# Routing and the step into the expert loop reordered in an attention and mixture-of-experts layer; masks with a sum, a fourth of the normalising on GpSimd, ones multiplied at the start

## The diff under test

Five things. VectorE's comparisons for `mask`, `diag` and `ge` become instructions that also write a sum that nothing reads. GpSimd normalises the last tile of each round from the third round on, and also takes VectorE's subtractions of the maximum; pieces of exponentials and of gates are now the same five. Seven of the eight `offset` calls go into the expert loop, one in each of its first seven turns, and `betas` moves from GpSimd to ScalarE. In the transition the second table and its copy come earlier. TensorE multiplies ones, 18 times, ahead of the first rows.

```diff
+    WARM = 18
-    exp_pieces = [(0, 8), (8, 16), (16, 24), (24, 28), (28, 32)]
-    gate_pieces = [(0, 8), (8, 16), (16, 28), (28, 32)]
+    pieces = [(0, 8), (8, 16), (16, 24), (24, 28), (28, 32)]
+    def of_pool(t):
+        return t >= 2 * RB and t % RB == RB - 1
...
 # GpSimd
+            def normalise(r):
+                t = RB * r + RB - 1
+                pool.wait_ge(nb_ready, r + 1)
+                pool.tensor_scalar(xn[:, t, :], x_sb[:, t, :], rstd[:, t:t + 1], nb[:, t:t + 1], ALU.mult, ALU.add).then_inc(xp_ready, 1)
             def less_max(k):
+                pool.tensor_tensor(topm[:, n, :], top[:, n, :], top[:, n, 0:1].to_broadcast([P, w, TOPK]), ALU.subtract).then_inc(topm_ready, 1)
                 pool.tensor_tensor(lg[:, n, :], lg[:, n, :], top[:, n, 0:1].to_broadcast([P, w, E]), ALU.subtract).then_inc(lgm_ready, 1)
...
+            normalise(7)
+            pool.wait_ge(s_vec, 16)
+            less_max(2)
             gates(0)
-            less_max(2)
-            offset(2)
             gates(1)
             less_max(3)
-            offset(3)
+            offset(0)
             gates(2)
+            less_max(4)
             gates(3)
-            offset(4)
-            offset(5)
+            gates(4)
...
             for m in (M, 0, 1, 2, 3):
                 gather(0, m)
-            offset(6)
-            offset(7)
-            pool.tensor_copy(betas[:, :].rearrange("p (k d) -> p k d", d=D), beta_b.unsqueeze(1).to_broadcast([P, 8, D])).then_inc(betas_set, 1)
             for g in range(NG):
...
                 scatter(g, 1)
+                if g + 1 < NR:
+                    offset(g + 1)
 # ScalarE
-                for t in range(RB * r, RB * r + RB):
+                for t in range(RB * r, RB * r + RB - of_pool(RB * r + RB - 1)):
                     act.activation(xn[:, t, :], x_sb[:, t, :], ACT.Identity, scale=rstd[:, t:t + 1], bias=nb[:, t:t + 1]).then_inc(xn_ready, 1)
...
             cum_copy(NR - 1)
+            values_copy(0)
             load_silu()
             silu(('s', 4))
-            values_copy(0)
             silu(('s', 5))
+            narrow_copy(1)
             silu(('s', 6))
             out_copy(0)
             silu(('s', 7))
-            narrow_copy(1)
             first_copy(0)
 # VectorE
-                dve.tensor_scalar(mask[:, RB * r + 1:RB * r + RB + 1, :], left[:, :, :], LOW / 3, None, ALU.is_lt).then_inc(mask_ready, 1)
+                dve.tensor_scalar(mask[...].rearrange("p n e -> p (n e)"), left[:, :, :].rearrange("p n e -> p (n e)"),
+                                  LOW / 3, None, ALU.is_lt, ALU.add, accum_out=unused[:, r:r + 1]).then_inc(mask_ready, 1)
...
-                dve.tensor_scalar(ge[:, :], slot[:, :], base[:, q:q + 1], None, ALU.is_ge).then_inc(hot_step, 1)
+                dve.tensor_scalar(ge[:, :], slot[:, :], base[:, q:q + 1], None, ALU.is_ge, ALU.add, accum_out=unused[:, NR:NR + 1]).then_inc(hot_step, 1)
...
-            less_max(4)
             weights_of(2)
+            weights_of(3)
             own_counts()
-            weights_of(3)
+            features(0)
+            weights_of(4)
             table_hot(0)
-            features(0)
             narrow_copy(0)
             table_compare(0)
             table_tokens(0)
             shared_mul(4)
             heads(0)
+            table_hot(1)
+            shared_mul(5)
+            shared_add(4)
             qk_product(0)
             qk_sum(0)
-            shared_mul(5)
-            shared_add(4)
             qk_inverse(0)
             attention_scale(0)
+            table_compare(1)
+            table_tokens(1)
             shared_mul(6)
             shared_add(5)
-            table_hot(1)
             shared_mul(7)
             shared_add(6)
             attention_y(0)
-            table_compare(1)
-            table_tokens(1)
             shared_add(7)
 # TensorE
+            pe.wait_ge(ones_set, 1)
+            for k in range(WARM):
+                pe.matmul(bank[2][:, 0:P], ones[:, :], ones[:, :], start=True, stop=True)
             pe.wait_ge(s_ident, 16)
             rows_up(0)
...
+            values(0)
             shared_up(4)
-            values(0)
             table(0)
...
             shared_up(6)
+            table(1)
             shared_down(5)
...
             out_projection(0)
-            table(1)
             first_rows(0)
```

More of the change, by code:

```diff
@@ L37, in block_kernel @@
     assert NG == B and M * NT == P and P + REST == CAP and EARLY == 8
-    exp_pieces = [(0, 8), (8, 16), (16, 24), (24, 28), (28, 32)]
-    gate_pieces = [(0, 8), (8, 16), (16, 28), (28, 32)]
-    exps_before = [1, 2, 4, 5]
+    pieces = [(0, 8), (8, 16), (16, 24), (24, 28), (28, 32)]
     ups = [('s', s) for s in range(EARLY)]
@@ L74, in block_kernel, with normalised @@
     adds_to = {u: max(n, 1) % 2 for n, u in enumerate(scatters)}
+    def of_pool(t):
+        return t >= 2 * RB and t % RB == RB - 1
+    def normalised(end):
+        pools = sum(of_pool(t) for t in range(end))
+        return end - pools, pools
     QUAD = 4
@@ L147, in block_kernel @@
         thr, cnt, tok, hit = (sb(n, [P, M + 1]) for n in ("thr", "cnt", "tok", "hit"))
-        past = sb("past", [P, 1])
+        past, unused = sb("past", [P, 1]), sb("unused", [P, NR + 2])
         le = sb("le", [P, M + 1, P], fp16)
@@ L187, in block_kernel @@
         acc_set, pad_set, xn_out = [sem(f"acc_set{i}") for i in range(2)], sem("pad_set"), [sem(f"xn_out{r}") for r in range(NR)]
-        gw_out = [sem(f"gw_out{h}") for h in range(len(gate_pieces))]
+        gw_out = [sem(f"gw_out{h}") for h in range(len(pieces))]
         cum_out = [sem(f"cum_out{r}") for r in range(NR)]
@@ L200, in block_kernel @@
         brep_done, fold_done = sem("brep_done"), sem("fold_done")
-        stat_d, aggr_d, var_ready, rstd_ready, nb_ready, xn_ready, xb_ready = (sem(n) for n in
-            ("stat_d", "aggregated", "var_ready", "rstd_ready", "nb_ready", "xn_ready", "xb_ready"))
+        stat_d, aggr_d, var_ready, rstd_ready, nb_ready, xn_ready, xp_ready, xb_ready = (sem(n) for n in
+            ("stat_d", "aggregated", "var_ready", "rstd_ready", "nb_ready", "xn_ready", "xn_by_pool", "xb_ready"))
         top_ready, left_ready, mask_ready = sem("top_ready"), sem("left_ready"), sem("mask_ready")
@@ L238, in tiles, with wait_normalised @@
             return slice(RB * r, RB * r + RB)
+        def wait_normalised(engine, end):
+            by_act, by_pool = normalised(end)
+            engine.wait_ge(xn_ready, by_act)
+            at_least(engine, xp_ready, by_pool)
         def h_view(n, which, width):
@@ L297, in gates_store @@
                 sp.wait_ge(gw_ready, h + 1)
-                n = slice(*gate_pieces[h])
+                n = slice(*pieces[h])
                 sp.dma_start(xng_g[:, n, :], lg[:, n, :]).then_inc(gw_out[h], 16)
             for r in range(NR):
-                sp.wait_ge(xn_ready, RB * (r + 1))
+                wait_normalised(sp, RB * (r + 1))
                 sp.dma_start(xng_x[:, tiles(r), :], xn[:, tiles(r), :]).then_inc(xn_out[r], 16)
@@ L318, in _ @@
             cum_store(NR - 1)
-            gates_store(3)
+            for h in range(3, len(pieces)):
+                gates_store(h)
             for r in range(NR - 2, NR):
@@ L398, in gates @@
             def gates(h):
-                n = slice(*gate_pieces[h])
+                n = slice(*pieces[h])
                 w = n.stop - n.start
-                pool.wait_ge(ex_ready, exps_before[h])
+                pool.wait_ge(ex_ready, h + 1)
                 pool.wait_ge(wt_ready, h + 1)
@@ L405, in less_max @@
             def less_max(k):
-                n = slice(*exp_pieces[k])
+                n = slice(*pieces[k])
                 w = n.stop - n.start
                 pool.wait_ge(left_ready, n.stop)
+                pool.tensor_tensor(topm[:, n, :], top[:, n, :], top[:, n, 0:1].to_broadcast([P, w, TOPK]), ALU.subtract).then_inc(topm_ready, 1)
                 pool.tensor_tensor(lg[:, n, :], lg[:, n, :], top[:, n, 0:1].to_broadcast([P, w, E]), ALU.subtract).then_inc(lgm_ready, 1)
@@ L413, in _ @@
             row_rstd(2)
+            normalise(2)
             pool.wait_ge(step_set, 1)
@@ L416, in _ @@
                 pool.memset(step[:, i, :, 0:i], 0.0).then_inc(step_set, 1)
-            pool.memset(zeros[:, :], 0.0).then_inc(zeros_set, 1)
             clear(0)
             row_rstd(3)
+            normalise(3)
+            pool.memset(zeros[:, :], 0.0).then_inc(zeros_set, 1)
             clear(1)
@@ L423, in _ @@
             row_rstd(4)
+            normalise(4)
             clear(2)
@@ L427, in _ @@
                 pool.tensor_copy(brep[:, k, :], bcol[:, k:k + 1].to_broadcast([P, P])).then_inc(brep_done, 1)
+            row_rstd(5)
+            normalise(5)
             less_max(0)
-            row_rstd(5)
-            pool.wait_ge(s_vec, 16)
-            offset(0)
             row_rstd(6)
+            normalise(6)
             less_max(1)
             row_rstd(7)
-            offset(1)
```

(45 more changed lines are left out.)

## What the kernel has to compute

```python
xn = _layernorm(x)
x = x + attention(xn) + ffn(xn)
# attention, 16 sequences of 256 tokens, 16 heads of 8:
q, k = elu((xn @ Wq + bq) @ Wq2 + bq2) + 1, elu((xn @ Wk + bk) @ Wk2 + bk2) + 1
S = einsum('bhld,bhle->bhde', k, q)
out = einsum('bhmd,bhde->bhme', v, S) / ((q * k).sum(-1) + EPS_QK)
y = gamma * layernorm(xn + out @ Wo + bo) + beta
# feed forward: a shared expert on all tokens, and the routed ones
gates = softmax(xn @ wg.T)
w_topk, idx_topk = top_k(gates, 8);  w_topk /= w_topk.sum(-1)
rank = position of the token among those of its expert     # valid if rank < 160
buf[se, rank] = xn[st]
h = einsum('ech,efh->ecf', buf, expert_w1)
out = einsum('ecf,ehf->ech', x1 * silu(x2), expert_w2)
combined = zeros.at[st].add(out * weight)
ffn = shared(xn) + combined
```

## The kernel as it stood

| | |
|---|---|
| three executions | 361.99, 363.64, 363.87 us |
| median | 363.64 us |
| the profiled execution, and its span | 364.39 us, 362.6 us |
| TensorE busy in the span | 329.1 us (91%) |
| VectorE, ScalarE, GpSimd busy | 285.8 us (79%), 195.3 us (54%), 268.0 us (74%) |
| of the chain that ended last: TensorE, VectorE, DMA, ScalarE, issue | 77%, 8%, 5%, 3%, 3% |
| TensorE busy from 100 to 320 us | 218.81 of 220 us |
| GpSimd busy from 100 to 320 us | 178.39 of 220 us |

### One profiled run, no edit

One profiled execution on the slowest core, in us unless ns is written; L12 is line 12 of the kernel. 1 busy time (PEld: TensorE's weight loads), 2 busy tenths in 40 slices (PEclk: granted clock), 3 DMA queues, 4 the chain that ended last, 5 costly groups with the idle time before them and its releaser, 6 DMA issues.

```text
span 362.6 us, 8781 instructions
## 1 busy us (share of the span) xinstructions
PE 329.1 (91%) x2876; PEld 312.4 (86%) x2876; DVE 285.8 (79%) x1101; ACT 195.3 (54%) x438; POOL 268.0 (74%) x250
## 2 busy tenths in 40 slices
PE   0998759779999999999999999999999999998980
PEld 0897649679999998999999999999998999997880
DVE  3599998868796978788888898888978887656483
ACT  3689742355565747475655646474755466542210
POOL 6675765646777878787788878778887877787581
PEclk9999988989999999999999999999999999999995
DMA  7996371249978787878887887878678877844697
GB/s 228 360 307 248 88 175 43 101 155 338 256 169 217 192 189 161 222 161 208 210 195 189 168 232 175 207 168 216 170 191 203 191 186 185 224 78 37 145 335 231
DMA packets 57036, 70.27 MB, mean 194 GB/s; under 512 B 11936, under 2 KB 44960, under 8 KB 56992
## 3 DMA queue, kind: packets, MB, share of 16 engines
q1 hardware_dynamic: 39520, 55.55, 48.1%
q0 software_dynamic: 15360, 13.12, 25.0%
q10 hardware_dynamic: 2112, 1.05, 1.0%
HBM read 54.26 MB, written 15.43 MB: 192 GB/s over the span
## 4 chain that ended last, share of the span: by engine, by line
PE 77%; DVE 8%; DMA 5%; ACT 3%; issue 3%; POOL 1%; SPq 1%; another core or an unknown queue 0%; DVEq 0%; POOLq 0%; ACTq 0%
PE bank L1251 28%; PE bank L1261 11%; PE bank L1186 9%; PE bank L1195 5%; PE bank L1296 3%; PE bank L1270 3%; DMA ew<-acc 3%; PE bank L1302 2%; PE bank L1309 2%; PE bank L1333 2%; PE bank L1317 2%; DMA acc<-ys,idx_r 1%; PE bank L1225 1%; PE bank L1131 1%; PE bank L1325 1%
## 5 line engine op out<-in xcount | busy, mean ns | idle before, releaser
L480 POOL DMA_INDIRECT acc<-ys,idx_g x64 | 102.8, 1606 | 29.1 <-issue 17.1
L1251 PE MATMUL bank<-xe,ew 128*128 128x160 f32 x768 | 117.8, 304 | 2.2 <-ACT xe L582 2.2
L1251 PEld LDWEIGHTS bank<-xe,ew 128*128 128x128 f32 x768 | 108.9, 192 | 3.7 <-ACT xe L582 2.4
L461 POOL DMA_INDIRECT gath<-xng,idx_g x80 | 80.7, 1008 | 31.4 <-issue 22.9
L555 ACT ACTIVATE si<-bank 128x480 f32<-128x480 f32 (+1 forms) x96 | 52.2, 543 | 68.3 <-PE bank L1186 28.5
L1261 PE MATMUL bank<-ew,ac 128*128 128x128 f32 x384 | 53.8, 276 | 1.4 <-issue 0.8
L1186 PE MATMUL bank<-xT,shw 128*128 128x128 f32 x384 | 52.7, 290 | 0.1
L1261 PEld LDWEIGHTS bank<-ew,ac 128*128 128x128 f32 x384 | 49.4, 191 | 3.4 <-issue 1.8
L741 DVE TENSOR_TENSOR ac<-si,bank 128x480 f32<-128x480 f32 x64 | 41.3, 646 | 12.0 <-PE bank L1251 5.5
L1186 PEld LDWEIGHTS bank<-xT,shw 128*128 128x128 f32 x384 | 49.2, 205 | 0.6 <-issue 0.4
L588 ACT ACTIVATE ys<-bank,gath 128x128 f32<-128x128 f32 x64 | 23.4, 366 | 16.4 <-PE bank L1261 13.4
(11 more groups left out here) (151 smaller groups left out, 613.3 us busy)
## 6 DMA issues: line engine op xcount, KB each, us to landing
ew<-in_expert_w SPq DMA_DIRECT2D x64, 384.0 KB
ew<-in_expert_w SPq DMA_DIRECT2D x64, 192.0 KB
ew<-acc SPq DMA_DIRECT2D x8, 512.0 KB, 5.7
x_sb<-in_x SPq DMA_DIRECT2D x8, 256.0 KB, 6.1
xng<-xn SPq DMA_DIRECT2D x8, 256.0 KB, 3.4
acc<-zeros SPq DMA_DIRECT2D x4, 512.0 KB, 3.2
acc<-betas SPq DMA_DIRECT2D x4, 512.0 KB
gath<-xng,idx_g POOLq DMA_INDIRECT x80
```

The lines of the kernel that those rows point to most:

```text
L461: pool.indirect_dma_start(out=gath[:, p, m, :], out_offset=None, in_=xng, in_offset=bass.IndirectOffsetOnAxis(ap=idx_g[:, g % 4, m:m + 1], ...
L480: pool.indirect_dma_start(out=acc[adds_to[g, m]], out_offset=bass.IndirectOffsetOnAxis(ap=idx, axis=0), in_=src, in_offset=None, compute_o ...
L1251: last = pe.matmul(h_view(n, half_ + 1, CAP)[:, c, :], ew[p][m][:, k * P:(k + 1) * P], xe[:, p, m, :], start=True, stop=True)
```

## Timing with the edit

Run time went down by 1.3%.

| | before | after |
|---|---|---|
| median of four executions each | 363.75 us | 357.94 us |
| after over before, with its 95% interval | | 0.9867 (0.9823 to 0.991) |
| the profiled execution, and its span | 364.39 us, 362.6 us | 357.7 us, 355.8 us |

What follows compares the result with a forecast made beforehand. TensorE was taken to work nearly without a gap from about 85 to 345 us, VectorE to bind from 17 to 47. Savings of 13 us less 3 for offsets gave net 10: 353.5 us, between 349 and 359.5.

Steps and rivals of the forecast that it cites:

- the charge of 3 us: Expert loop: seven offsets, 9 us on GpSimd, cost 3 us, as its waits in the first two groups absorb part.
- The ones, forecast 2.8 us: Start, until 17 us: multiplying ones has TensorE at full pace when the first rows come, saving about 2.8 us.
- The rounds, forecast 3 us: From 17 to 47 us: cheaper masks 2.4 us, moved subtractions and last diagonal about 1.5; TensorE's rounds leave perhaps 3.
- The first table, forecast 2 us: In the table: `ohm` takes 1.75 us beside GpSimd's additions, 0.68 later; with these gone, 2 us saved.
- The first gathered rows 1.5 us sooner by the earlier second table: Before the expert loop: copying the second table earlier lets the first gathered rows through 1.5 us sooner.
- The first expert group, forecast 4 us: First expert group: second table done before ends TensorE's 2.21 us wait and halves 3.35 us of matmuls, about 4 us.

## Afterwards

### Why the direction was right and the size was not

The forecast was 13 us gained ahead of the expert loop and in its first group, 3 us lost in the loop, and 10 us (353.5 us) in all. Measured were 357.94 us, a ratio of 0.9867 (0.9823 to 0.991): the time lies in the range of 349 to 359.5 us, and the gain of 4.8 us is about half of the forecast one. By the traces 10.5 us were gained up to the second group, 2.5 less than forecast, and against the 4.8 of the ratio some 5.7 of them were given back later, where 3 were forecast.

**The main cause.** The gain does not come without the ones or without the sums: without the ones the changed kernel took 361.57 us (ratio to before 0.9972), without the sums 362.68 us (0.9994). A large part is lost again to the seven `offset` additions of GpSimd in the loop: with them left out the kernel took 351.13 us (0.9694), so they cost 0.0173, or 6.3 us. The step of the forecast that failed is the charge of 3 us for them. It took GpSimd's waits in the first two groups, some 8 us, to absorb the most part. In the changed kernel these waits are still there, 6.94 and 2.18 us, but both end before the first offset starts, which stands behind the scatters in GpSimd's order (timeline of the changed kernel):

```profile
68.06 1.62 POOL L503 DMA_INDIRECT acc<-ys,idx_g  x1 [6.94 <-ACT ys L610]
...
74.47 1.59 POOL L503 DMA_INDIRECT acc<-ys,idx_g  x1 [2.18 <-PE bank L1235]
75.53 1.83 POOL L411 TENSOR_TENSOR xn<-xn,vpack 128x512 f32<-128x512 f32 x1
```

From then on the queue was full: in the loop a scatter takes 1.6 us, a gather 1.0, each with 0.3 us of issue, and five of each make 16 us of a group's 16.4. With an offset two scatters start 3.05 us apart (91.98 and 95.03 us), without one 1.89 (281.88 and 283.77). So a turn with an offset needs some 17.2 us of GpSimd (an estimate: 16.05 and 1.16), 0.85 more than TensorE's 16.36, which is 6 us in seven turns. The gathers for the next group came after TensorE needed them: it waited 4.9 us for them from 60 to 330 us, where before it had not waited in the loop, and 1.6 us with the offsets gone.

An offset costs in a second way, which the forecast did not price: it holds up VectorE. In the changed kernel four operations of VectorE took 1.08 to 2.69 us beside an offset, among them one of 128 columns that takes 0.33 us otherwise. With the second table moved back to its late place the waits for gathers nearly vanished (0.9 us), but an operation of VectorE took 2.44 to 2.72 us at each of the seven offsets, and groups 1 to 9 were as slow as in the changed kernel, 137.9 against 137.7 us. Without the offsets it was 131.7. How the 6.3 us divide between the full queue and the held VectorE is open: the run without offsets takes both away.

**The ones, forecast 2.8 us: right.** VectorE's fourth statistics, the first line below before and the second after the change, started at 14.07 us in place of 17.26. Without the ones alone they started at 16.65, so 2.6 of these 3.2 us are theirs, and the kernel took 3.8 us more.

```profile
17.26 0.87 DVE L717 BATCH_NORM_STATS2 st<-x_sb 128x6 f32<-128x128 f32 x4
...
14.07 0.87 DVE L742 BATCH_NORM_STATS2 st<-x_sb 128x6 f32<-128x128 f32 x4
```

In the trace before, twelve matmul records took 2.87 us at first and 1.56 after 17 us, 1.84 times as long, near the ratio of the engine's two levels of 1.2 and 2.4 GHz; after the ones they take 1.56 us from the first shared tile on. By the Trainium skill, "TensorE: Matmul & The Clock Gate", Part 1, the clock is held back by default and activity releases it; the traces agree, 2.88 us without the ones and 1.56 with them.

**The rounds, forecast 3 us: 2.5.** The last mask started at 39.85 us in place of 45.49, 5.6 us sooner, of which 3.2 are the start's. The masks fell from 742 to 420 ns, as estimated. That is not the worth of the sums, though: without them, with the rest of the change in place, the masks took 1059 ns, the first of them 2.53 us while GpSimd was at its memsets, and the first gathered rows came 5.7 us later. So the cost of a mask without a sum goes by what GpSimd does at that moment, and an average of the kernel before does not carry over to another order of GpSimd's work. By the Trainium skill, "SBUF — State Buffer", section "Who interferes with whom", VectorE and GpSimd share a pair of ports that one instruction holds to its end, and `tensor_scalar` can take it, but not in the form that also writes its accumulator. The traces agree: every mask with a sum took 0.42 us, and without one 0.29 to 2.53.

**The first table, forecast 2 us: 1.7.** Its indices were ready at 49.14 us in place of 56.52, 7.4 us sooner, of which 5.6 were there at the last mask.

**The first gathered rows 1.5 us sooner by the earlier second table: failed.** This is the other term that was mis-sized: at the first rows the lead had not grown by 1.5 us but shrunk by 1.0, to 6.4. The second table now stands ahead of two shared tiles on VectorE, and TensorE waited 1.45 us for one of them. With the table late again the rows came at 59.96 us, against 59.02, so the order brings at most 0.9 us there; what else took from the lead was not isolated.

**The first expert group, forecast 4 us: 4.1, in part by another way than the one named.** From first rows to second rows it fell from 18.96 to 14.89 us. The forecast counted a wait of 2.21 us for ScalarE and the half pace of the third expert's twelve matmuls behind it (3.35 us), and had both end with the earlier second table. In the changed kernel the wait is 0.38 us and the matmuls take 1.90. With the table late again the group took 15.54 us, and the whole kernel 357.07 us (0.984, 0.9791 to 0.9889), no difference that could be measured. In the kernel before, VectorE's operation of five columns, `thr`, took 2.03 us beside two of GpSimd's additions and the copy of `betas` behind them, and it ends with that copy; all three are gone from there in the changed kernel:

```profile
65.48 2.03 DVE L842 TENSOR_TENSOR thr<-cpack,nar 128x5 f32<-128x5 f32 x1
...
64.01 2.50 POOL L392 TENSOR_TENSOR xn<-xn,vpack 128x512 f32<-128x512 f32 x2
66.44 1.04 POOL L494 COPY betas<-vpack 128x1024 f32<-128x1024 f32 x1
```

With the late table and the additions back, but not the copy, the group took 16.79 us: the wait of 2.21 us was there again, and the matmuls behind it took 1.90 us all the same. The granted clock was 1.00 there, and 0.55, near the lower level of 1.2 GHz, in the kernel before from 75.28 to 78.60 us. So the wait goes when either the table comes early (0.4 us with the additions back) or the additions leave (0.96 us with the table late), and the half pace is a loss of its own, 1.45 us, that does not follow from this wait. In the kernel before TensorE had also stood idle 1.51 us ahead of the first rows, against 0.38 us here; why its clock fell only there was not tested, and neither was the copy of `betas` by itself.

**The exchange itself.** With the offsets back ahead of the loop and the second table early, the kernel took 357.95 us (0.9875): the loop kept its lead, but a five-column operation of VectorE was held for 3.04 us behind two additions, with the shared tiles behind it, and the first rows came 6.7 us later. With the offsets ahead and the table late, it took 354.70 us (0.9791, 0.9743 to 0.9839). So the move of the offsets and the new order of the table together probably cost the change some 3 us; the intervals just overlap, so this is likely and not settled. The parts do not add up, since each of them decides what another collides with.

### What to carry to other kernels

Work moved off a crowded stage is not free on a queue that is already full: seven additions of 1.27 us, 8.9 us in all, cost 6.3 here. Add up the target engine's instructions with their issue gaps, and not its busy share, 74% here; and see whether the waits that are to absorb the work come before or after its place in the order. A short operation of VectorE that can be held behind GpSimd is dangerous where others queue behind it; a form that was never held in these traces is slower alone (0.42 against 0.29 us for a mask) and far better in the crowd. And a part that undoes another's collision must be tested beside that other part, not by itself only.

### What the runs showed that was not expected

- A mask without a sum took up to 2.53 us beside memsets of GpSimd, which only write.
- The wait moves as well as goes: in the changed kernel VectorE's four-column `var` took 1.03 us at 15.38 us, beside the memset of `diag`, where it takes 0.17 us otherwise.
- An offset in the loop shows as 1.81 us, 1.27 alone ahead of the loop, but its record overlaps the scatter before it; it puts the next scatter off by 1.16 us.
- The granted clock of the kernel before reads 1.00 of full speed from 10 to 17 us, while twelve matmul records took 2.87 us there and 1.56 later: in this stretch the durations, and not the column, told the level.
